# Fourth layer: one transpose of 2048 columns for a pair of heads, behind the next pair's minima

**Profile.** One profiled execution on the slowest core, in us unless ns is written; L12 is line 12 of the kernel. 1 busy time (PEld: TensorE's weight loads), 2 busy tenths in 40 slices (PEclk: granted clock), 3 DMA queues, 4 the chain that ended last, 5 costly groups with the idle time before them and its releaser, 6 DMA issues. The chain is left out here.

```text
span 5769.4 us, 138045 instructions
## 1 busy us (share of the span) xinstructions
PE 5507.3 (95%) x58164; PEld 2208.0 (38%) x58164; DVE 5416.2 (94%) x8136; ACT 5129.8 (89%) x6073; POOL 899.9 (16%) x889
## 2 busy tenths in 40 slices
PE   8999999999999999999999999997869999999998
PEld 2333333333333333333333333333435455454454
DVE  8999999999999999999999999997759999999998
ACT  8999999999999999999999999995858888888887
POOL 0000000000000011111111111111312222222223
PEclk9999999999999999999999999998869999999999
DMA  1000000000000000000000000000621110111100
GB/s 42 20 19 16 20 20 20 16 20 20 16 20 20 16 20 20 16 20 16 19 20 16 20 16 20 19 17 24 171 67 32 33 36 25 32 34 35 32 29 15
DMA packets 144490, 156.45 MB, mean 27 GB/s; under 512 B 51782, under 2 KB 119110, under 8 KB 143878
## 3 DMA queue, kind: packets, MB, share of 16 engines
q1 hardware_dynamic: 143238, 147.55, 9.3%
q10 hardware_dynamic: 640, 0.07, 0.0%
HBM read 137.10 MB, written 2.10 MB: 24 GB/s over the span
## 5 line engine op out<-in xcount | busy, mean ns | idle before, releaser
L323 DVE TENSOR_SCALAR a_hidden<-a_B,a_A 128x1024 f32<-128x1024 f32 x4992 | 3591.4, 791 | 86.1 <-PE apsS L214 66.6
L249 ACT ACTIVATE a_hidden<-a_B,a_A 128x1024 f32<-128x1024 f32 x3200 | 3425.0, 1139 | 201.2 <-PE apsS L214 197.5
L214 PE MATMUL apsS<-a_hidden,a_w_sel 128*32 128x512 f32 x32768 | 3561.3, 593 | 11.4 <-DVE a_hidden L323 11.2
L214 PEld LDWEIGHTS apsS<-a_hidden,a_w_sel 128*32 128x32 f32 x32768 | 1044.6, 110 | 2425.3 <-issue 2035.9
L652 PE MATMUL m3S<-xT,Q 64*128 64x512 f32 x2048 | 602.0, 662 | 132.5 <-ACT x_even L696 89.7
L668 PE MATMUL m3O<-ZT,Xr 32*64 32x256 f32 x16384 | 581.0, 415 | 4.3 <-DVE ZT L745 4.3
L696 ACT ACTIVATE x_even<-m3S,bias 128x512 f32<-128x512 f32 x684 | 433.9, 688 | 168.0 <-PE m3S L652 145.5
L668 PEld LDWEIGHTS m3O<-ZT,Xr 32*64 32x64 f32 x16384 | 360.6, 143 | 320.2 <-issue 220.8
L745 DVE STREAM_TRANSPOSE ZT<-x_even 128x1024 f32<-128x1024 f32 x342 | 422.0, 1237 | 57.2 <-ACT x_even L705 52.6
L736 DVE CUSTOM_DVE_ANT_0 x_even<-x_even,mask 128x1024 f32<-128x1024 f32 x342 | 440.3, 1322 | 6.1 <-ACT x_even L696 5.9
L705 ACT ACTIVATE x_even<-x_even,low 128x1024 f32<-128x1024 f32 x342 | 393.8, 1152 | 0.0
(11 more groups left out here) (157 smaller groups left out, 3038.5 us busy)
## 6 DMA issues: line engine op xcount, KB each, us to landing
a_adj_in<-adj SPq DMA_DIRECT2D x128, 512.0 KB, 3.6
adj_in<-adj SPq DMA_DIRECT2D x128, 512.0 KB, 4.1
Xr<-x_odd SPq DMA_DIRECT2D x128, 64.0 KB, 3.1
out<-yn SPq DMA_DIRECT2D x64, 32.0 KB, 1.5
x_even<-x SPq DMA_DIRECT2D x1, 256.0 KB, 2.8
wqT<-L_wqT SPq DMA_DIRECT2D x1, 130.0 KB, 2.6
wkT<-L_wkT SPq DMA_DIRECT2D x1, 130.0 KB, 2.6
wvT<-L_wvT SPq DMA_DIRECT2D x1, 130.0 KB, 2.9
```

The source lines that it names most:

```text
L214: last = pe.matmul(psS[k % 2][32 * q:32 * q + 32, h * HALF:(h + 1) * HALF], w["sel"][layer][:, 30 - 2 * p:62 - 2 * p], hidden[:, (k * GROU ...
L249: act.activation(hidden[:, (k * GROUPS + p) % SLOTS, q, :], B2[:, g % 2, :], ACT.Relu, bias=A2[:, g % 2, pair:pair + 1]).then_inc(hid_act, 1)
L323: dve.tensor_scalar(hidden[:, (k * GROUPS + p) % SLOTS, q, :], B2[:, g % 2, :], A2[:, g % 2, pair:pair + 1], 0.0, ALU.add, ALU.max).then_i ...
```

**Timings so far.**

| | before |
|---|---|
| median of 3 runs | 5770.39 us (5767.14 to 5773.13) |
| the profiled execution, its own time | 5771.78 us |
| its span | 5769.4 us |
| PE busy in the span | 5507.3 us (95%) |
| PE weight loads | 2208.0 us (38%) |
| DVE busy | 5416.2 us (94%) |
| ACT busy | 5129.8 us (89%) |
| POOL busy | 899.9 us (16%) |
| mean granted clock of PE | 0.972 of full speed |

**Reference program.**

```python
def _L3_gnn_ref(atom_embeddings, edges, Wq, bq, Wk, bk, Wv, bv, edge_bias, Wp, bp):
    ...
    scores = jnp.einsum('bmhd,bnhd->bhmn', q, k) * scale
    scores = scores + jnp.transpose(edge_bias[edges], (0, 3, 1, 2))
    scores = jax.nn.leaky_relu(scores, NEG_SLOPE)
    mask = (edges > 0)[:, None, :, :]
    scores = jnp.where(mask, scores, jnp.asarray(-1000000000.0, dtype=scores.dtype))
    attn = jax.nn.softmax(scores, axis=-1)
    out = jnp.einsum('bhmn,bnhd->bmhd', attn, v).reshape(b, m, h * d)
    return out @ Wp + bp
...
x = _layernorm(x + _L3_gnn_ref(x, adj, ...), axis=-1)
```

**Modification.** DVE transposes both heads of a pair in one operation over 2048 columns, once both are exponentials, and does so after the two minima of the next pair; before, the first head was turned ahead of them. ZT is stored by head (8 runs of 1024 elements) and no longer by block, so the transpose writes contiguous memory, and the weighting matmuls read their 256 columns as 8 runs of 32 elements that lie 1024 elements apart. The count of the semaphore `turned` is now by pair, and the waits on it follow. Z is cut from the same memory as three pairs.

```diff
--- before.py
+++ after.py
@@ -493,7 +493,8 @@
     adj_in, mask, ZT, OT, prod = buf["adj_in"], buf["mask"], buf["ZT"], buf["OT"], buf["prod"]
     part, y, yn, den, low, rden = buf["part"], buf["y"], buf["yn"], buf["den"], buf["low"], buf["rden"]
     stats, mv, vare, rstd, halfc = buf["stats"], buf["mv"], buf["vare"], buf["rstd"], small[:, 8:9]
-    Z = lambda k, e: Zs[2 * (k % 3) + e]
+    Z2 = lambda k: Zs[k % 3]
+    Z = lambda k, e: Zs[k % 3][:, e, :]
 
     with ExitStack() as ctx:
         sem = lambda s: ctx.enter_context(nc.semaphore("m3" + s))
@@ -656,7 +657,7 @@
             def weigh(m, first_step, end):
                 b = m // tiles
                 if first_step == 0:
-                    pe.wait_ge(turned, HEADS * (m + 1))
+                    pe.wait_ge(turned, PAIRS * (m + 1))
                     pe.wait_ge(xr_loaded, 256 * (b + 1))
                     if m >= 1:
                         pe.wait_ge(o_out, m)
@@ -666,7 +667,7 @@
                         for e in range(2):
                             at = 2 * step + e
                             last = pe.matmul(psO[C * e:C * e + C, a, 0:32 * HEADS], Xr[rows, b % 2, at * C:(at + 1) * C],
-                                             ZT[rows, m % 3, at, :], start=step == 0, stop=step == blocks // 2 - 1)
+                                             ZT[rows, m % 3, :, 32 * at:32 * at + 32], start=step == 0, stop=step == blocks // 2 - 1)
                 if end == blocks // 2:
                     last.then_inc(weighed, 1)
 
@@ -692,7 +693,7 @@
                     if half == 0 and s == 0:
                         act.wait_ge(aux_out, done("row_term", b, 0))
                 if half == 0 and k >= 3:
-                    act.wait_ge(turned, 2 * (k - 3) + e + 1)
+                    act.wait_ge(turned, k - 2)
                 act.activation(Z(k, e)[:, half * HALF:(half + 1) * HALF], psS[(4 * k + 2 * half + e) % 3][:, :], ACT.Prelu,
                                bias=bias[:, b % 2, head:head + 1], scale=-HEAD_SLOPE * w["scale"],
                                alpha=1.0 / HEAD_SLOPE).then_inc(leaky_ready, 1)
@@ -736,13 +737,13 @@
                 dve.tensor_tensor_reduce(out=Z(k, e), in0=Z(k, e), in1=mask[:, m % 2, :], scale=1.0, scalar=-LOWEST,
                                          op0=ALU.add, op1=ALU.min, accum_out=low[:, k % 4, e:e + 1]).then_inc(min_ready, 1)
 
-            def turn(k, e):
+            def turn(k):
                 m, h = divmod(k, PAIRS)
-                dve.wait_ge(probs_ready, 2 * k + e + 1)
-                if h == 0 and e == 0 and m >= 3:
+                dve.wait_ge(probs_ready, 2 * k + 2)
+                if h == 0 and m >= 3:
                     dve.wait_ge(weighed, m - 2)
-                at = 32 * (2 * h + e)
-                dve.transpose(ZT[:, m % 3, :, at:at + 32], Z(k, e).rearrange("p (b i) -> p b i", i=32)).then_inc(turned, 1)
+                dve.transpose(ZT[:, m % 3, 2 * h:2 * h + 2, :].rearrange("p e (b i) -> p (e b) i", i=32),
+                              Z2(k).rearrange("p e (b i) -> p (e b) i", i=32)).then_inc(turned, 1)
 
             def aux(job):
                 what, b, i = job
@@ -789,15 +790,13 @@
                 if 1 <= i <= U + 3 * PAIRS:
                     for job in aux_jobs(i - 1, 1):
                         aux(job)
-                if 1 <= i <= U:
-                    turn(i - 1, 0)
                 for job in aux_jobs(i, 0):
                     aux(job)
                 if i < U:
                     masked_min(i, 0)
                     masked_min(i, 1)
                 if 1 <= i <= U:
-                    turn(i - 1, 1)
+                    turn(i - 1)
                 m, r = divmod(i, PAIRS)
                 if r == 0 and 3 <= m < T + 3:
                     deviations(m - 3)
@@ -918,8 +917,8 @@
                 heads_constants(nc, w, wqT, wkT, wvT, wp, bqB, bvB, edge[:, :], bp[:, :])
             more = sg("Z3", [P, 2, n])
             buf = dict(Q=sg("Q", [P, 2, PAIRS, P]), xT=sg("xT3", [P, 2, n]), bias=sg("bias3", [P, 2, tiles * HEADS]),
-                       Xr=sg("Xr", [P, 2, n // 32 * C]), ZT=sg("ZT", [P, 3, n // 32, HEADS * 32]),
-                       Z=[X[0][:, i * n:(i + 1) * n] for i in range(4)] + [more[:, i, :] for i in range(2)],
+                       Xr=sg("Xr", [P, 2, n // 32 * C]), ZT=sg("ZT", [P, 3, HEADS, n]),
+                       Z=[X[0][:, i * 2 * n:(i + 1) * 2 * n].rearrange("p (e j) -> p e j", e=2) for i in range(2)] + [more[:, :, :]],
                        adj_in=sg("adj_in3", [P, n], I32)[:, :], mask=sg("mask3", [P, 2, n], BF16),
                        OT=sg("OT", [P, HEADS, P])[:, :, :], prod=sg("prod", [P, HEADS * C])[:, :],
                        part=sg("part", [P, HEADS * C])[:, :], y=sg("y3", [P, 2, C]), yn=sg("yn", [P, 2, C]),
```

**Effect.** Run time went up by 0.73%.

| | before | after |
|---|---|---|
| median | 5769.97 us (5767.14 to 5773.13, 4 runs) | 5815.11 us (5802.55 to 5815.33, 4 runs) |
| the profiled execution, its own time | 5771.78 us | 5815.07 us |
| its span | 5769.4 us | 5813.2 us |
| PE idle ahead of the weighting, for the transposes | 4.3 us | 38.7 us |
| DVE busy | 5416.2 us | 5383.1 us |

The kernel became slower: ratio 1.0073, 95% interval 1.0057 to 1.0089, 45 us. DVE's busy time fell by 33 us all the same. One of the four executions of the changed kernel took 5802.55 us, so a difference of some 12 us between two kernels, four executions each, can be chance; the waits in the traces are the firmer numbers.

What follows compares the result with a forecast made beforehand. PE was taken to set the pace, with DVE off its chain. The later weighting start, 64 times 0.22 us, gave 14 us of slowdown, with strided reads priced at nothing: 5783 us predicted, from 5762 to 5808.

Steps and rivals of the forecast that it cites:

- the direction: Whole kernel: predicted slower, at 5783 us, with chances 0.52 slower, 0.36 same and 0.12 faster.
- PE sets the pace and DVE is off the chain of work that sets the time: Between tiles: PE runs without a gap, idle only 4.3 us over the run for transposes; DVE is busy but off this chain.
- joining two operations frees at most 0.1 us per pair: DVE's transposes: a joined pair needs about 2.3 us, not two times 1.16; at most 0.1 us freed, 256 times, nobody waiting.
- the last transpose would end 0.6 us later and PE start 0.2 to 0.3 us later, 14 us in all: End of each tile: transpose ends about 4844.05, not 4843.43; weighting starts near 4844.15, not 4843.87; 64 times 0.22 is 14 us.
- the sum itself: Last pair of a tile: minima start about 4839.45, then 2.26 us of minima and 2.3 us of transpose end about 4844.05.
- the weighting's clock might shift more tiles to the slow side: Weighting of a tile, 3.49 or 1.98 us by PE's clock: a longer gap may make more tiles slow; risk without a total.
- the strided read costs nothing: Weighting matmuls: reading runs of 32 elements with a stride was priced at nothing.

**Why the prediction was wrong: the direction held, the wait per tile was a third of the real one.**

**The main cause.** The kernel became slower, 5815 us for 5770, because the last transpose of each tile of 128 rows ends after PE has finished the scores ahead of the weighting, and PE waits for it: 38.7 us in the run against 4.3 before. In most tiles it was 0.66 or 0.67 us, in a good dozen 0.45, and in seven nothing. It is the order that does it. With nothing changed but the first head's transpose put behind the next pair's minima, as an operation of its own and with the storage as before, the kernel took 5806 us and PE waited 36.2 us. With the storage alone it took 5771 us, and PE waited 4.3 us.

**That PE sets the pace and DVE is off the chain of work that sets the time:** right of the kernel before, wrong as a licence to add up the change as if DVE stayed off it. DVE was busy for 94% of the span, and what kept it off the chain was about half a microsecond per tile. In the profile after the chain that ended last has 8% on DVE where it had 1%.

**That joining two operations frees at most 0.1 us per pair:** right. The joined one takes 2.303 us against 1.237 for one head, and the work behind it starts 2.23 us after it began where two single ones need 2.29 to 2.33 (2.29 back to back, in the run with the order alone). That is 1.07 us for 1024 more columns, 0.96 columns per ns. The Trainium skill says in "Vector Engine (DVE) Microarchitecture Reference", section 3.8, that the transposing array is pipelined to keep one element per cycle and lane; the trace fits that, with those 0.96 per ns. So only the fixed part of an operation can be saved, and the rule in "VectorE: DVE Perf Modes" of the Trainium skill (section "Rules for kernel authors") to keep the number of operations small is worth 0.1 us or less each here. No time came of it, as DVE had idle time where it was saved.

**That the last transpose would end 0.6 us later and PE start 0.2 to 0.3 us later, 14 us in all:** this is the step that failed, by size. The mechanism was named, with its 64 occurrences, but the wait was 0.66 us in most tiles and not 0.22, and in all it grew by 34.4 us and not by 14. A part of that is in the sum itself: its own rows give 0.28 us (4844.15 against 4843.87), 18 us in all, and it went on with 0.22. Three more things were left out.

- The minima do not start at the instant when ScalarE's scores are there, but 0.17 us behind it, as the run with only the second pair head by head shows. With only the last pair joined, which is the case that the prediction's sum describes, PE waited 0.44 us per tile, twice the 0.22.
- The sum looked at the last pair only. Every first head that was moved behind its minima left a place where DVE idled for ScalarE. Before, one such idle time (about 2.6 us ahead of the minima of the third pair) was filled by the first head of the second pair. Moved, this 1.16 us stands in a stretch in which DVE has no gap (15.4 us, before 14.1). In the same stretch the minima of the last pair took 3.1 us instead of 2.4: they now run beside POOL's first additions, which DVE's product starts; before, a transpose ran beside these. So the last minima start behind the previous transpose, about 0.25 us later than ScalarE would have let them. With the last pair put back to the old order and the others left joined PE still waited 0.72 us in many tiles, 34.0 us in all, and the kernel took 5803 us.
- The tile from which the times were read had its scores at a low clock: 1.24 us, at a granted clock of 0.86, for 1.13 us at 1.00. That put their end 0.1 us later, and so made the wait look 0.1 us shorter.

So there are two ways to a late last transpose, the tail (minima and two heads behind ScalarE's scores) and the gapless stretch. They are not terms of a sum but rivals for the same moment: the later one counts. So mending one of them gave little. With the last pair alone put back the kernel took 5803 us, with the second alone 5803, with both 5778, against 5815 with neither and 5770 with all. PE waited 34.0, 28.4 and 13.9 us in these three, against 38.7 and 4.3. The waits are firmer than the 12 us between 5803 and 5815, as one execution of the changed kernel took 5802.6. The last 8 us are, by that run's timeline and not by a run of their own, the third pair's share: its joined transpose ran until 4833.63, when ScalarE had been done with the first head of the last pair since 4832.70, and PE waited 0.23 us.

How much of the second way is the order by itself, and how much POOL, no run separates. By the rows, as an estimate: POOL's 0.7 us is more than the 0.25 us by which the gapless stretch ran late, so without it the tail alone, 0.45 us per tile, would be left. The tail needs no POOL: with only the last pair joined the minima of that pair took 2.4 us, and PE waited 0.44.

**That the weighting's clock might shift more tiles to the slow side:** a real term, in both directions, and small in the change itself. In a slow weighting (4843.87) of the kernel before the granted clock was 0.55, in a fast one (4822.52) 1.00. The weighting matmuls were busy for 586.6 us against 581.0. Over the variants it went from 572.2 to 594.3 us, with the same work, and moved two of the expected times by 9 and 13 us.

**That the strided read costs nothing:** right, 416 ns against 415 for a matmul with the storage changed alone.

What makes up the 43.8 us between the two spans (5813.2 and 5769.4): 34.4 us of waiting for the transposes, of which 1.5 are in the last tile, 5.6 of slower weighting, and 4 that were not traced to one line (the scores and other matmuls of PE were busy for 7 us longer, with 3 us less of other idle time). Two more terms cancel. In 14 tiles, two in each of seven graphs, DVE copies the next graph's xT 0.8 us too late for PE behind the same stretch (11.8 us in all, no such wait before), and in the same tiles PE then waits 0.85 us less for ScalarE's scores (12 us in all):

```profile
4383.22 0.65 DVE L752 COPY xT<-m3A 128x512 f32<-128x512 f32 x1
...
4383.92 1.04 PE L632 MATMUL m3A<-xT,Wqk 64*128 64x128 f32 x7 [0.84 <-DVE xT L752]
...
4387.06 1.13 PE L653 MATMUL m3S<-xT,Q 64*128 64x512 f32 x4 [1.13 <-ACT Z L697]
```

**What to carry to other kernels.**

An engine that is busy for 94% and "off the chain" has a slack in each period (here half a microsecond per tile), and a reordering must be added up over the whole period from the last idle time of that engine to the event that others wait for, not over the last operation alone. Short pieces of work that stand ahead of a wait for another engine are free because they fill it; moving them behind the wait, to join them with a second piece, pays their length to save 0.1 us, and can also put other work beside an engine that slows it, as the minima beside POOL here. Where two chains end at the same event, mending one may show little, so experiments should put back both parts, each alone and together.

**What the runs showed of the hardware.**

- DVE and POOL slow each other only under some operations. POOL's subtraction and scaling of 64 columns took 0.59 us beside a transpose (kernel before) and 2.11 us beside the minima (kernel after), and the addition of 128 columns 0.46 and 1.32 us; the minima beside such additions took 1.78 and 1.46 us instead of 1.22. The minima beside the subtraction stayed at 1.22 us: there only POOL lost. Before and after:

```profile
4857.26 0.46 POOL L584 TENSOR_TENSOR part<-part 128x128 f32<-128x128 f32 x1
...
4867.67 0.59 POOL L601 TENSOR_SCALAR yn<-y,mv,rstd 128x64 f32<-128x64 f32 x1
```

```profile
4847.87 1.32 POOL L585 TENSOR_TENSOR part<-part 128x128 f32<-128x128 f32 x1
...
4858.50 2.11 POOL L602 TENSOR_SCALAR yn<-y,mv,rstd 128x64 f32<-128x64 f32 x1
```

  The Trainium skill's "GPSIMD Engine Reference", section 1, says that POOL's SBUF interfaces are shared with VectorE and contended by DVE instructions with two SBUF inputs; the minimum has two (Z and the mask) and the transpose one, and the trace agrees. Over the whole run the minima were no slower (1311 ns in the mean against 1322), as before the change others of them ran beside POOL's making of the mask (2.04 us at 4868.41). What the order did was to move the slow ones into DVE's gapless stretch, where they cost about 0.7 us. That keeping POOL away from them would bring back part of the time was not tried.
- The first weighting of a tile, 64 matmuls, takes 1.98 us or up to 3.7 us. Ahead of the scores before it (1.13 us) PE is idle for 1.98 us in nearly all tiles of the kernel before, slow and fast alike, so that idle time alone does not decide it. In the changed kernel the 14 tiles with the late xT have an idle time of 1.13 us there, and 13 of the 14 had the fast weighting. Which tiles fall on the slow side nearly repeats every 8 or 16 tiles within a run and differs between variants. What sets it was not settled.
